# A graph-transformer layer on one core: a new order for the stage that counts edges, x2's low halves moved from VectorE to GpSimd, and another way to sum shift times W1

## The chip, the cores and the metric

The kernel runs on one core of one Trainium2 chip. The metric is the device time of one execution in microseconds; the median of several runs is given. One further execution was taken with the hardware profiler, and all rows come from that one.

## The reference, cut to what matters

N = 1250 rows of D = 1024, E = 20000 edges. `xn` is the layer norm of `x`; three parts are added to `x`.

```python
xn = layernorm(x)
# gnn: h = xn @ W; e = exp(-leaky_relu(al[src] + ar[dst])); per source: sum(e * h[dst]) / sum(e); elu
# mix: x2 = layernorm(xn) * ln1_g + ln1_b;  q, k, v = x2 @ wq + bq, x2 @ wk + bk, x2 @ wv + bv   (16 heads of 64)
#      qp, kp = cos/sin of the projected q, k;  attn = qp (kp^T v);  xa = xn + attn @ wo + bo
#      z = layernorm(xa) * ln2_g + ln2_b;  mix = xa + relu(z @ w1 + b1) @ w2 + b2
x = x + gnn + mix
x = x + bitlinear_ffn(layernorm(x))        # ternary weights, rounded activations
```

## The kernel before, in words

All matmuls that need fp32 accuracy are three fp32r matmuls of split operands: a high half (ScalarE rounds it) and a low half (the rest, by a subtraction), and the products lo x hi, hi x lo, hi x hi are added in PSUM. The 1250 rows are 10 tiles of 125.

The program is five stages with a barrier between them. The change touches three.

**The front**, `count_and_second_norm`. It counts the edges between each destination and each source: 160 chunks of 125 edges sorted by destination, 20 windows of 125 keys (a key is a destination and a half of the sources). For each window VectorE writes for every chunk that touches it a one-hot row of sources, `hot_s` (L474, 125x628), and one of keys, `hot_k` (L476, 125x125), and TensorE multiplies them (L575, two matmuls of 314 columns) into the window's counts. The chunks of the windows, as counted from the one-hots between the rows of L590, are 39, 18, 12, 12, then 9 for each of windows 4 to 9, 6, 9, and 6 for each of windows 12 to 19: 198 in all. Three slots of one-hots are used in a ring: VectorE waits (`s_used`) until TensorE is through with a slot. A small matmul with zeros (L590) closes a window, ScalarE copies its counts out of PSUM (`keep_counts`, L342), and TensorE may start window t only when window t-2 was copied.

Between the windows the same engines make x2, the second layer norm of x, transposed. ScalarE takes the statistics of all 10 tiles (L329, L333), GpSimd works out the factors in a chain of small operations (L293 to L321), and then per tile: ScalarE normalises (L347), TensorE turns eight 125x128 blocks (L537), ScalarE applies gain and bias from PSUM (L358, eight operations), ScalarE rounds to `x2_hi` (L363), and VectorE subtracts to get `x2_lo` (`keep_lo`, L453). One tile is done after each of windows 1 to 10. `first_run` (L554) then starts the value product of the first head pair (three thirds V0, V1, V2 of about 416 rows, 24 matmuls each) and half of the first third of the keys (K0, 12 matmuls), 6 or 9 matmuls after each window from window 6 on.

**The stage behind it**, `linear_attention_and_node_features`. TensorE starts with the other half of K0 and the whole of K1 (`key_run`, L1681), turns the values (L1707), waits for the projection matrix that GpSimd prepares (`s_prep`, L1182 to L1189), then forms phases (L1723), K2, and enters a loop over eight head pairs.

**The projection**, `project_attention`. TensorE multiplies the attention with wo, tile by tile (`products`, L2161, 48 matmuls of 512 columns a tile, p_o alternating between two places). Behind tiles 0 and 1 it sums shift times W1: 4 x 8 fp32 products with a moving operand of one column (L2172). ScalarE and VectorE split W1 (L2055, L2131), ScalarE scales x (`residual`, L2025), GpSimd adds `bo` (L2076), VectorE adds (`add`, L2107) and so frees p_o, and the attention of the next tile is loaded, rounded (L129) and subtracted (L133).

## Time and profile before

| | |
|---|---|
| median of 3 runs | 1197.4 us (1196.35 to 1198.54) |
| the profiled execution | 1196.34 us, its span 1194.2 us |
| TensorE matmul busy | 1143.5 us (96% of the span) |
| VectorE / ScalarE / GpSimd busy | 744.5 / 706.9 / 326.1 us |
| the front (0 to the first matmul of the next stage) | 142.36 us |
| mean granted TensorE clock | 0.991 |

The time of the execution is 2.1 us more than the span, which is what lies around the first and the last instruction. The profiled execution is 1.1 us under the median. In the table by stages TensorE is busy all the time outside the front and the seams of the stages, so what happens elsewhere counts only where TensorE waits for it.

### The profile page before, as it was taken

To read this page: it belongs to the slowest core of one execution; us is meant where nothing else is said; L and a number is where in the kernel's file an instruction comes from. 1 tells how busy PE (TensorE), PEld (TensorE's weight loads), DVE (VectorE), ACT (ScalarE), POOL (GpSimd) and SP (SyncE) were. 2 spreads that over 40 slices of the span, in tenths; PEclk is the share of its full clock that TensorE was granted. 3 is DMA by queue.
4 is the path that set the end of the run, shared out by engine and by line. 5 is a ranking of instruction groups with operands and counts; after the bars stand their busy time and mean duration, and the time that the engine had idled before them with its cause. 6 is when DMAs were issued, how large, how long until landed. Compare 5 with 4: busy or idle time off the path is not lost. (4 is left out here: it accounts for less than half of the span.)

```text
span 1194.2 us, 19300 instructions
## 1 busy us (share of the span) xinstructions
PE 1143.5 (96%) x6673; PEld 1007.8 (84%) x6673; DVE 744.5 (62%) x1291; ACT 706.9 (59%) x1080; POOL 326.1 (27%) x294
## 2 busy tenths in 40 slices
PE   4899899999999999999899999999999999999997
PEld 2456699999999999999778878999988888887784
DVE  7998645655656556666774777777764222655646
ACT  8696287777787877777875343333344432554554
POOL 1300133424242424242122110666624331211100
PEclk9999999999999999999999999999997999999999
DMA  9001220202020202020537467233253323612103
GB/s 231 17 27 33 69 54 2 74 0 74 0 74 0 74 0 74 0 74 12 185 123 232 144 198 221 51 91 90 80 193 103 104 74 117 193 35 70 35 1 103
DMA packets 73893, 99.46 MB, mean 83 GB/s; under 512 B 27561, under 2 KB 54985, under 8 KB 73326
## 3 DMA queue, kind: packets, MB, share of 16 engines
q1 hardware_dynamic: 70378, 86.11, 25.8%
q0 software_dynamic: 3456, 12.58, 3.5%
q8 instruction: 35, 0.57, 0.2%
q14 instruction: 24, 0.19, 0.1%
HBM read 77.04 MB, written 21.63 MB: 83 GB/s over the span
## 5 line engine op out<-in xcount | busy, mean ns | idle before, releaser
L1178 POOL TENSOR_TENSOR cos_sin_lo<-cos_sin,cos_sin_hi 125x1024 fp32r<-125x1024 f32 (+1 forms) x40 | 95.7, 2392 | 224.2 <-ACT cos_sin_hi L1290 224.2
L1681 PE MATMUL rows_in_psum<-x,mix_hi_q 128*128 128x416 f32 (+1 forms) x384 | 104.0, 352 | 0.0
L1681 PE MATMUL rows_in_psum<-x,mix_hi_k 128*128 128x416 f32 (+1 forms) x376 | 101.8, 352 | 0.0
L879 PE MATMUL rows_in_psum<-h_hi,a_lo 125*125 125x342 f32 x300 | 96.4, 321 | 4.9 <-POOL a_lo L712 3.0
L1785 PE MATMUL rows_in_psum<-x,xt_hi 128*125 128x512 f32 x320 | 100.7, 396 | 0.0
L575 PE MATMUL rows_in_psum<-hot_s,hot_k 125*125 125x314 bf16 x396 | 88.5, 329 | 12.6 <-DVE hot_k L476 11.5
L879 PE MATMUL rows_in_psum<-h_lo,a_hi 125*125 125x342 f32 x300 | 95.7, 319 | 0.0
L879 PE MATMUL rows_in_psum<-h_hi,a_hi 125*125 125x342 f32 x300 | 95.7, 319 | 0.0
L1681 PE MATMUL rows_in_psum<-x,mix_hi_v 128*128 128x416 f32 (+1 forms) x336 | 91.3, 353 | 0.0
L575 PEld LDWEIGHTS rows_in_psum<-hot_s,hot_k 125*125 125x125 bf16 x396 | 42.1, 140 | 57.0 <-DVE hot_k L476 55.7
L1290 ACT ACTIVATE cos_sin_hi<-cos_sin 125x1024 fp32r<-125x1024 f32 (+1 forms) x80 | 83.7, 1047 | 8.3 <-PE rows_in_psum L1763 6.6
L474 DVE TENSOR_SCALAR hot_s<-iota_s,ends 125x628 bf16<-125x628 f16 x198 | 75.4, 381 | 10.5 <-PE rows_in_psum L575 6.4
L1513 DVE TENSOR_SCALAR whole_turns<-rows_in_psum 125x512 f32<-125x512 f32 (+1 forms) x80 | 54.6, 682 | 39.9 <-PE rows_in_psum L1733 37.7
L2161 PE MATMUL rows_in_psum<-wo_rest,at_hi 128*125 128x512 f32 x280 | 76.7, 396 | 0.0
L1275 ACT ACTIVATE cos_sin<-part_turn 125x512 f32<-125x512 f32 (+1 forms) x80 | 50.0, 625 | 44.0 <-DVE part_turn L1515 43.1
L1681 PEld LDWEIGHTS rows_in_psum<-x,mix_hi_q 128*128 128x128 f32 x384 | 72.1, 188 | 0.7
L1681 PEld LDWEIGHTS rows_in_psum<-x,mix_hi_k 128*128 128x128 f32 x376 | 70.7, 188 | 0.6
L1785 PEld LDWEIGHTS rows_in_psum<-x,xt_hi 128*125 128x125 f32 x320 | 59.5, 186 | 13.7
L1785 PE MATMUL rows_in_psum<-x,xt_lo 128*125 128x512 f32 x160 | 65.4, 409 | 5.2 <-DVE x L1523 5.1
L1681 PE MATMUL rows_in_psum<-x,mix_lo_k 128*128 128x416 f32 (+1 forms) x188 | 66.4, 353 | 2.4 <-PEq L162 2.4
L1519 DVE TENSOR_TENSOR cos_sin_lo<-cos_sin,cos_sin_hi 128x1000 fp32r<-128x1000 f32 (+1 forms) x40 | 63.1, 1579 | 8.5 <-ACT cos_sin_hi L1290 8.0
L1681 PE MATMUL rows_in_psum<-x,mix_lo_q 128*128 128x416 f32 (+1 forms) x192 | 67.7, 353 | 0.3 <-DVE xt_lo L1541 0.3
(344 smaller groups left out, 3093.2 us busy)
## 6 DMA issues: line engine op xcount, KB each, us to landing
x_in<-in_x_dram SPq DMA_DIRECT2D x31, 448.0 KB
attn_dram<-attn_t SPq DMA_DIRECT2D x8, 625.0 KB, 4.1
at_in<-attn_dram SPq DMA_DIRECT2D x10, 500.0 KB, 4.7
x_in<-gnn_dram SPq DMA_DIRECT2D x10, 448.0 KB
mix_in_v<-in_L_mix_wv_dram SPq DMA_DIRECT2D x8, 512.0 KB, 6.1
mix_in_k<-in_L_mix_wk_dram SPq DMA_DIRECT2D x8, 512.0 KB, 4.8
mix_in_q<-in_L_mix_wq_dram SPq DMA_DIRECT2D x8, 512.0 KB, 6.9
f_in<-in_L_ffn_w_gate_dram POOLq DMA_DIRECT2D x8, 512.0 KB, 4.5
```

What stands on the lines that cost most here:

```text
L474: dve.tensor_scalar(hot_s[:, slot, :], iota_s[:], ends[:, at, 0:1].rearrange("p a b -> p (a b)"), None, ALU.is_equal)
L575: last = pe.matmul(p_cnt[0:T, t % TURNS, n, 0:w], hot_k[:, slot, 0:T], hot_s[:, slot, a:a + w], start=start, stop=(stop and n == 0))
L879: last = pe.matmul(p_o[0:T, i % 2, n, 0:H_COLS], stationary(left, i, d), right[:, d, cols], start=(d == 0 and m == 0), stop=(d == NT - 1 a ...
L1178: pool.tensor_tensor(full(cs_lo, k), full(cs, k), f32(full(cs_hi, k)), ALU.subtract).then_inc(s_cslo[0], 1)
L1275: act.activation(step_view(cs, k, 1), rows(part, k), ACT.Sin, scale=TWO_PI)
L1290: act.activation(full(cs_hi, k), full(cs, k), ACT.Copy).then_inc(s_cshi, 1)
L1513: dve.tensor_scalar(flat(whole, k), flat(p_p, k), MAGIC, -MAGIC, ALU.add, ALU.add).then_inc(s_whole, 1)
L1519: dve.tensor_tensor(full(cs_lo, k), full(cs, k), f32(full(cs_hi, k)), ALU.subtract).then_inc(s_cslo[1], 1)
L1681: last = pe.matmul(p_w[:, n, 0:w], left[which][:, k, :], right[:, k, a:a + w], start=(k == 0 and m == 0), stop=(k == K8 - 1 and m == 2))
L1785: last = pe.matmul(p_h(i)[:, n, :], left[i % 2][:, k, :], right[:, k, n * 512:(n + 1) * 512], start=(k == 0 and m == 0), stop=(k == K8 - 1 ...
L2161: last = pe.matmul(p_o[i % 2][0:T, n, :], left[i % 2][:, k, :], right[:, n * 512:(n + 1) * 512], start=(k == 0 and m == 0), stop=(k == K8 ...
```

## The change

1. The one-hots get six slots, three for even and three for odd windows. The first three chunks of a window go to its own three slots, and only the chunks behind them wait, each for the chunk three before it. A window is closed by two matmuls with zeros instead of one. The tables of edges lie in x2's place.
2. The factors of the layer norm are worked out for tiles 0 to 3 and then for 4 to 9, both by GpSimd.
3. `x2_lo` of all ten tiles is subtracted by GpSimd in place of VectorE.
4. Tiles are turned after windows 0 (two), 1 to 5, 7, 8, 9; tiles 1, 3, 5 use another pair of PSUM banks. ScalarE's order follows.
5. Five whole runs lie in the front: V0, K0, V1, V2, K1, nine matmuls after each of windows 6 to 18 and three after window 19. VectorE keeps k_lo of K0 (`keep_key`). The next stage starts with turning the values and K2.
6. In the projection VectorE forms shift times W1 summed over its eight blocks (eight operations of 128x512, two each behind `add` of tiles 1 to 4), and TensorE multiplies the sum with a column of ones (4 products of one column) behind tile 5. The attention of tile 2 is loaded at the start and that of later tiles two ahead; `residual(1)` comes after W1's high halves, `add(0)` after the first two low halves.

```diff
-        AFTER = {w: (w - 1,) if 1 <= w < 1 + NT else () for w in range(WINDOWS)}
-        FIRST_WINDOWS = 2
-
-        RUNS = {6: ((0, 0, 2),), 7: ((0, 2, 4),), 8: ((0, 4, 6),), 9: ((0, 6, 8),), 10: ((1, 0, 2),), 11: ((1, 2, 5),), 12: ((1, 5, 8),),
-                13: ((2, 0, 3),), 14: ((2, 3, 6),), 15: ((2, 6, 8),), 16: ((3, 0, 2),), 17: ((3, 2, 4),)}
-        VALUES_KEPT = {10: 0, 13: 1, 16: 2}
-        KEYS_LOW = 14
+        FIRST_TILES = 4
+        OTHER_BANKS = (1, 3, 5)
+        TURNED = {0: (0, 1), 1: (2,), 2: (3,), 3: (4,), 4: (5,), 5: (6,), 7: (7,), 8: (8,), 9: (9,)}
+
+        V0, V1, V2, K0, K1 = (VALUE, 0), (VALUE, 1), (VALUE, 2), (KEY, 0), (KEY, 1)
+        RUN_BANK = {V0: 0, K0: 1, V1: 0, V2: 0, K1: 1}
+        RUNS = {6: ((V0, 0, 3),), 7: ((V0, 3, 6),), 8: ((V0, 6, 8), (K0, 0, 1)), 9: ((K0, 1, 4),), 10: ((K0, 4, 7),),
+                11: ((K0, 7, 8), (V1, 0, 2)), 12: ((V1, 2, 5),), 13: ((V1, 5, 8),), 14: ((V2, 0, 3),), 15: ((V2, 3, 6),),
+                16: ((V2, 6, 8), (K1, 0, 1)), 17: ((K1, 1, 4),), 18: ((K1, 4, 7),), 19: ((K1, 7, 8),)}
+        ENDED = {8: V0, 11: K0, 13: V1, 16: V2}
+        DONE_AT = {V0: 1, K0: 2, V1: 3, V2: 4, K1: 5}
+        KEYS_KEPT = 12
+        VALUES_LOW, KEYS_LOW = 4, 8
...
+            def factors(at, first, past):
+                cols = slice(first, past)
+                var, rstd, rstd2 = core.var[:, cols], core.rstd[:, cols], core.rstd2[:, cols]
+                pool.wait_ge(s_stat, 3 * past)
...
+            factors(0, 0, FIRST_TILES)
+            factors(RSTD_STEPS, FIRST_TILES, NT)
+            for i in range(NT):
+                pool.wait_ge(s_hi, i + 1)
+                cols = slice(i * T, (i + 1) * T)
+                pool.tensor_tensor(x2_lo[:, :, cols], x2[:, i % 2], f32(x2_hi[:, :, cols]), ALU.subtract).then_inc(s_lo, 1)
...
-            for t in range(FIRST_WINDOWS):
-                if t == 1:
-                    act.wait_ge(s_rstd, RSTD_STEPS)
-                    for i in range(2):
-                        normalise(i)
+            act.wait_ge(s_rstd, RSTD_STEPS)
+            for i in range(FIRST_TILES):
+                normalise(i)
+            keep_counts(0)
+            act.wait_ge(s_gb, 1)
+            affine(0)
+            affine(1)
+            keep_counts(1)
+            mix_high(VALUE)
+            affine(2)
+            keep_counts(2)
+            act.wait_ge(s_rstd, 2 * RSTD_STEPS)
+            for t in range(3, 7):
+                normalise(t + 1)
+                affine(t)
                 keep_counts(t)
-                if t == 0:
-                    for which in range(3):
-                        act.wait_ge(core.mix_loaded[which], 16)
-                        act.activation(core.mix_hi[which][:], core.mix_in[which][:], ACT.Copy).then_inc(core.mix_hi_ready[which], 1)
-            act.wait_ge(s_gb, 1)
-            for t in range(FIRST_WINDOWS, WINDOWS):
-                for i in AFTER[t - 1]:
-                    if i + 2 < NT:
-                        normalise(i + 2)
-                    affine(i)
-                if t in VALUES_KEPT:
-                    keep_values(VALUES_KEPT[t])
+            mix_high(KEY)
+            normalise(8)
+            affine(7)
+            keep_counts(7)
+            normalise(9)
+            affine(8)
+            keep_counts(8)
+            affine(9)
+            keep_run(V0)
+            keep_counts(9)
+            mix_high(QUERY)
+            keep_counts(10)
+            for t in range(11, WINDOWS):
                 keep_counts(t)
+                if t in ENDED:
+                    keep_run(ENDED[t])
...
-            def keep_lo(i):
-                dve.wait_ge(s_hi, i + 1)
-                cols = slice(i * T, (i + 1) * T)
-                dve.tensor_tensor(x2_lo[:, :, cols], x2[:, i % 2], f32(x2_hi[:, :, cols]), ALU.subtract).then_inc(s_lo, 1)
...
-                    def onehots(count, chunk, slot):
-                        dve.wait_ge(s_used, count)
+                    def onehots(chunk, slot):
                         at = bass.ds(chunk, 1)
                         dve.tensor_scalar(hot_s[:, slot, :], iota_s[:], ends[:, at, 0:1].rearrange("p a b -> p (a b)"), None,
                                           ALU.is_equal)
                         dve.tensor_scalar(hot_k[:, slot, 0:T], iota_k[:, t, 0:T], ends[:, at, 1:2].rearrange("p a b -> p (a b)"),
                                           None, ALU.is_equal).then_inc(s_hot, 1)
-
-                    onehots(dve.snap(done, min_val=0, max_val=DONE_MOST) + 1, first, 0)
+                    own = t % 2 * HOT
+                    dve.wait_ge(s_used, dve.snap(past_windows, min_val=0, max_val=DONE_MOST) + HOT)
+                    dve.reg_mov(past_windows, done)
+                    for j in range(HOT):
+                        onehots(first + j, own + j)
+                    dve.reg_add(done, done, HOT)
                     with dve.Fori(first + HOT, past, HOT) as g:
-                        before = dve.snap(done, min_val=0, max_val=DONE_MOST)
+                        before = dve.snap(done, min_val=HOT, max_val=DONE_MOST)
                         for j in range(HOT):
-                            onehots(before + j + 2, g + j, (j + 1) % HOT)
+                            dve.wait_ge(s_used, before + (j + 1))
+                            onehots(g + j, own + j)
                         dve.reg_add(done, done, HOT)
-                    before = dve.snap(done, min_val=0, max_val=DONE_MOST)
-                    for j in range(1, HOT):
-                        onehots(before + j + 1, first + j, j)
-                    dve.reg_add(done, done, HOT)
                 window_onehots(0)
                 dve.wait_ge(s_vt, 1)
                 dve.tensor_copy(core.cols[:], p_cols[:, 0:COLUMN_COUNT]).then_inc(s_gb, 1)
-                window_onehots(1)
-                for t in range(2, WINDOWS):
-                    if t == 3:
+                for t in range(1, WINDOWS):
+                    window_onehots(t)
+                    if t == VALUES_LOW:
                         mix_low(VALUE)
                     if t == KEYS_LOW:
                         mix_low(KEY)
-                    for i in AFTER[t - 2]:
-                        keep_lo(i)
-                    window_onehots(t)
+                    if t == KEYS_KEPT:
+                        keep_key(K0)
...
+                before = [n for n in range(i) if (n in OTHER_BANKS) == (i in OTHER_BANKS)]
                 for half in range(2):
-                    if i:
-                        pe.wait_ge(s_x2, 2 * i - 1 + half)
+                    if before:
+                        pe.wait_ge(s_x2, 2 * before[-1] + half + 1)
+                    elif i in OTHER_BANKS and half == 1:
+                        pe.wait_ge(s_gb, 1)
...
-                    else:
-                        pe.wait_ge(core.values_kept, n + 1)
+                    pe.wait_ge(s_lo, (a + w - 1) // T + 1)
+                    if run == V0:
+                        pe.wait_ge(s_x2, 2 * OTHER_BANKS[-1] + 2)
+                    elif run == K1:
+                        pe.wait_ge(core.keys_kept, 1)
+                    elif which == VALUE:
+                        pe.wait_ge(core.values_kept, n)
...
-                    chunk(pe.snap(done, min_val=0, max_val=DONE_MOST) + 1, 0, start=True)
+                    own = t % 2 * HOT
+                    before = pe.snap(done, min_val=0, max_val=DONE_MOST)
+                    for j in range(HOT):
+                        chunk(before + (j + 1), own + j, start=(j == 0))
+                    pe.reg_add(done, done, HOT)
                     with pe.Fori(first + HOT, past, HOT):
-                        before = pe.snap(done, min_val=0, max_val=DONE_MOST)
+                        before = pe.snap(done, min_val=HOT, max_val=DONE_MOST)
                         for j in range(HOT):
-                            chunk(before + j + 2, (j + 1) % HOT)
+                            chunk(before + (j + 1), own + j)
                         pe.reg_add(done, done, HOT)
-                    before = pe.snap(done, min_val=0, max_val=DONE_MOST)
-                    for j in range(1, HOT):
-                        chunk(before + j + 1, j, stop=(j == HOT - 1))
-                    pe.reg_add(done, done, HOT)
-                    pe.matmul(p_cnt[0:T, t % TURNS, 1, 0:2], zeros[:], zero_rows[:, 0:2], start=False, stop=True).then_inc(s_tile, 1)
+                    for n in range(2):
+                        last = pe.matmul(p_cnt[0:T, t % TURNS, n, 0:2], zeros[:], zero_rows[:, 0:2], start=False, stop=True)
+                    last.then_inc(s_tile, 1)
                 count_window(0)
                 pe.wait_ge(core.vectors_loaded, 16 * len(COLUMNS))
                 pe.transpose(p_cols[:, 0:COLUMN_COUNT], core.vectors[:], ident[0:COLUMN_COUNT, 0:COLUMN_COUNT]).then_inc(s_vt, 1)
-                for t in range(1, WINDOWS):
-                    count_window(t)
-                    for i in AFTER.get(t, ()):
-                        transposes(i)
+                for t in range(WINDOWS):
+                    if t:
+                        count_window(t)
                     for part in RUNS.get(t, ()):
                         first_run(*part)
+                    for i in TURNED.get(t, ()):
+                        transposes(i)
...
-            key_run(0, 0, half, K8)
             transpose_v(0, 0)
-            key_run(0, 1)
+            key_run(0, 2, 0, 3)
             transpose_v(0, 1)
             pe.wait_ge(s_prep, 5)
             key_phases(0, 0)
-            key_run(0, 2, 0, half)
+            key_run(0, 2, 3, 6)
             transpose_v(0, 2)
             key_phases(0, 1)
-            key_run(0, 2, half, K8)
...
             core.load_wo(sp, K8 - 1)
+            core.load_attention(sp, 2, 0)
             core.move(sp, core.gnn_dram[NT - 2], core.attended[:, 0, :], core.gnn_stored[0])
             core.load_x(sp, 0, 0)
             core.move(sp, bo, spread(inp["L0_mix_bo"], T), s_bo)
@@ -1999,14 +2050,17 @@
                 sp.wait_ge(s_wolo, 3 + n)
                 sp.dma_start(raw[:, 2 + n, :].rearrange("p (a f) -> p a f", a=2),
                              inp["L0_mix_w1"][n * 256:(n + 1) * 256, :].rearrange("(a p) f -> p a f", p=128)).then_inc(s_raw[2 + n], 16)
+            sp.wait_ge(s_alo, 2)
+            core.load_attention(sp, 3, 1)
             sp.wait_ge(s_gnn, 1)
             core.move(sp, core.gnn_dram[LAST], gnn, core.gnn_stored[LAST % 2])
             core.load_x(sp, 1, 1)
             for i in range(2, NT):
-                sp.wait_ge(s_alo, i - 1)
                 sp.wait_ge(s_x1, i - 1)
-                core.load_attention(sp, i, i % 2)
                 core.load_x(sp, i, i % 2)
+                if i + 2 < NT:
+                    sp.wait_ge(s_alo, i + 1)
+                    core.load_attention(sp, i + 2, i % 2)
...
             residual(0)
-            residual(1)
+            attention_hi(2)
             for k in range(K8):
                 act.wait_ge(s_raw[2 + k // 2], 32)
                 act.activation(core.w1_hi[:, k, :], w1_raw(k), ACT.Copy, scale=g2[:, k:k + 1]).then_inc(s_whi, 1)
-                if k == K8 // 2:
-                    attention_hi(2)
+            residual(1)
             stats(0)
...
-            add(0)
+            def shift_times_w1(k):
+                if k == 0:
+                    dve.tensor_scalar(shift_sum[:], w1_raw(k), b2c[:, k:k + 1], None, ALU.mult).then_inc(s_shift, 1)
+                else:
+                    dve.wait_ge(s_shift, k)
+                    dve.scalar_tensor_tensor(shift_sum[:], w1_raw(k), b2c[:, k:k + 1], shift_sum[:], ALU.mult, ALU.add).then_inc(s_shift, 1)
+
+            core.attention_lo(dve, 2)
             for k in range(K8):
+                if k == 2:
+                    add(0)
                 dve.wait_ge(s_whi, k + 1)
                 dve.scalar_tensor_tensor(core.w1_lo[:, k, :], w1_raw(k), g2[:, k:k + 1], f32(core.w1_hi[:, k, :]), ALU.mult,
                                          ALU.subtract).then_inc(s_wlo, 1)
-                if k == K8 // 2:
-                    core.attention_lo(dve, 2)
-            dve.wait_ge(s_c, 1)
-            dve.tensor_tensor(core.c1[:], p_c, b1c, ALU.add).then_inc(s_ck, 1)
             for i in range(2, NT):
                 if i > 2:
                     core.attention_lo(dve, i)
                 add(i - 1)
+                if i in (2, 3, 4, 5):
+                    shift_times_w1(2 * i - 4)
+                    shift_times_w1(2 * i - 3)
+                if i == 6:
+                    dve.wait_ge(s_c, 1)
+                    dve.tensor_tensor(core.c1[:], p_c, b1c, ALU.add).then_inc(s_ck, 1)
                 if i == 8:
...
             products(0, first=True)
             products(1)
-            for n in range(W1_PARTS):
-                pe.wait_ge(s_raw[2 + n], 32)
-            pe.wait_ge(s_hp, 1)
-            for f in range(F4):
-                for k in range(K8):
-                    last = pe.matmul(p_c[:, f:f + 1], w1_raw(k)[:, f * 128:(f + 1) * 128], b2c[:, k:k + 1], start=(k == 0),
-                                     stop=(k == K8 - 1))
-            last.then_inc(s_c, 1)
+            def sum_of_shift():
+                pe.wait_ge(s_hp, 1)
+                pe.wait_ge(s_ones, 1)
+                pe.wait_ge(s_shift, K8)
+                for f in range(F4):
+                    last = pe.matmul(p_c[:, f:f + 1], shift_sum[:, f * 128:(f + 1) * 128], ones[:], start=True, stop=True)
+                last.then_inc(s_c, 1)
...
             for i in range(2, NT):
                 products(i)
+                if i == 5:
+                    sum_of_shift()
```

## Rows read from the trace of the kernel before

**Rows 1.** The page: granted TensorE clock in 40 slices, tenths of full speed.

```profile
PEclk9999999999999999999999999999997999999999
```

**Rows 2.** Groups of instructions, 0 to 330 us: count | busy us, mean ns | idle before.

```profile
L474 DVE TENSOR_SCALAR hot_s<-iota_s,ends 125x628 bf16<-125x628 f16 x198 | 75.4, 381 | 10.5 <-PE rows_in_psum L575 6.4 <-issue 3.0
...
L453 DVE TENSOR_TENSOR x<-x_rows,x 128x1000 fp32r<-128x1000 f32 x10 | 12.0, 1200 | 3.1 <-ACT x L363 3.1
...
L457 DVE TENSOR_TENSOR mix_lo_v<-mix_in_v,mix_hi_v 128x1024 fp32r<-128x1024 f32 x1 | 1.2, 1222 | 0.0
```

**Rows 3.** Timeline of the front: start us, duration us, engine, line, operation.

```profile
46.88 0.14 PEld L590 LDWEIGHTS rows_in_psum<-zero_rows,zeros 125*125 125x125 bf16 x1
...
61.23 0.84 PEld L537 LDWEIGHTS rows_in_psum<-ident,x_rows 125*128 125x128 f32 x8
...
97.00 0.14 PEld L590 LDWEIGHTS rows_in_psum<-zero_rows,zeros 125*125 125x125 bf16 x1
```

**Rows 4.** Timeline of the front, windows 18 and 19.

```profile
133.13 0.14 PEld L590 LDWEIGHTS rows_in_psum<-zero_rows,zeros 125*125 125x125 bf16 x1
...
134.33 0.86 PEld L575 LDWEIGHTS rows_in_psum<-hot_s,hot_k 125*125 125x125 bf16 x6
...
135.11 0.38 DVE L474 TENSOR_SCALAR hot_s<-iota_s,ends 125x628 bf16<-125x628 f16 x1 [0.30 <-PE rows_in_psum L575]
...
136.91 0.14 PEld L590 LDWEIGHTS rows_in_psum<-zero_rows,zeros 125*125 125x125 bf16 x1
...
139.65 0.14 PEld L590 LDWEIGHTS rows_in_psum<-zero_rows,zeros 125*125 125x125 bf16 x1
```

**Rows 5.** GpSimd's groups, shapes apart: the same subtraction elsewhere.

```profile
L1178 POOL TENSOR_TENSOR cos_sin_lo<-cos_sin,cos_sin_hi 128x1000 fp32r<-128x1000 f32 x16 | 37.6, 2350 | 108.1 <-ACT cos_sin_hi L1290 108.1
```

**Rows 6.** Timeline of GpSimd's factor chain, without and beside one-hots.

```profile
36.82 0.21 POOL L300 TENSOR_SCALAR first_rstd<-roots 125x10 f32<-125x10 f32 x1
...
39.97 2.05 POOL L293 TENSOR_TENSOR rstd<-var,minus_half 125x10 f32<-125x10 f32 x1
...
44.26 0.38 DVE L474 TENSOR_SCALAR hot_s<-iota_s,ends 125x628 bf16<-125x628 f16 x1
44.32 0.39 POOL L300 TENSOR_SCALAR first_rstd<-roots 125x10 f32<-125x10 f32 x1
...
44.73 0.38 DVE L474 TENSOR_SCALAR hot_s<-iota_s,ends 125x628 bf16<-125x628 f16 x1
```

**Rows 7.** Timeline at 861 us: GpSimd and VectorE, both with two SBUF inputs.

```profile
861.40 3.38 POOL L716 TENSOR_TENSOR x_in<-x_in,b 125x1024 f32<-125x1024 f32 x1
...
862.45 3.39 DVE L133 TENSOR_TENSOR at_lo<-at_in,at_hi 128x1000 fp32r<-128x1000 f32 x1
```

**Rows 8.** Timeline of the start of the second stage.

```profile
142.36 0.43 PE L1681 MATMUL rows_in_psum<-x,mix_lo_k 128*128 128x418 f32 x1 [2.41 <-PEq L162]
...
144.98 0.43 PE L1681 MATMUL rows_in_psum<-x,mix_lo_k 128*128 128x416 f32 x1
...
148.07 0.46 POOL L1189 TENSOR_TENSOR proj_both<-proj_hi 128x128 fp32r<-128x128 f32 x1
...
149.87 0.36 PE L1723 MATMUL rows_in_psum<-proj_hi,k_lo 128*125 128x256 f32 x1
```

**Rows 9.** TensorE's timeline in the projection, and a stretch of it.

```profile
899.68 11.55 PE L2172 MATMUL rows_in_psum<-columns,raw_weights 128*128 128x1 f32 x64
911.09 1.20 PE L2161 MATMUL rows_in_psum<-wo_first,at_lo 128*125 128x512 f32 x2
...
924.39 0.63 PE L2161 MATMUL rows_in_psum<-wo_first,at_lo 128*125 128x512 f32 x2
```

**Rows 10.** Stages of 2 us: busy us (count) of PE, PEld, DVE, ACT, POOL, granted clock, DMA share, GB/s.

```profile
904.00:906.00 2.00, 2.00 (x11) 2.00 (x11) 2.00 (x3) 2.00 (x4) 0.55 (x1) 0.50 0.16 57
```

**Rows 11.** Timeline of the projection ahead of tile 2.

```profile
888.53 0.63 PE L2161 MATMUL rows_in_psum<-wo_first,at_lo 128*125 128x512 f32 x2
...
892.41 2.40 POOL L2079 TENSOR_TENSOR rows<-rows,x_in 125x1024 f32<-125x1024 f32 x1 [20.97 <-DVE rows L2127]
```

158 lines of the change are left out of this document (89 added, 69 removed).

## The prediction

> **What bounds the kernel now.** The page's shares come first: TensorE has work in 96% of the span, so the other engines count only where TensorE waits for them. Such places are the front (0 to 142.36 us, [rows 8]) and, in another way, 902 to 915 us, where the granted clock is at half speed [rows 1, 10]. In the front I read the groups [rows 2] and then the timeline. A pair of one-hots starts 0.47 us behind the pair before (44.26 and 44.73, [rows 6]), and 198 pairs are 93 us of the 123 from the first pair to the last; the ten subtractions of `x2_lo` are 12.0 us of VectorE's time [rows 2]. The rest is a ring of waits: three chunks ahead, TensorE eats them at 0.29 us each (0.86 us for three, [rows 4]), and the fourth pair starts 0.78 us after TensorE's start (134.33 to 135.11). So a window of six chunks with six matmuls of a run before it takes 3.78 us (133.13 to 136.91), where VectorE alone would need 2.8. Windows 2 to 9 end 50.1 us after window 1 (46.88 to 97.00, [rows 3]), windows 10 to 19 take 42.65 us more [rows 3, 4].
>
> **The front without GpSimd's share.** A matmul of a run takes 0.193 us: 24 of them and three short transposes (0.25 us) lie between 144.98 and 149.87 [rows 8].
> Up to the end of window 1: two tiles are turned ahead of window 1 (2 x 0.84 us, [rows 3]), while VectorE copies the columns and fills three slots; I take +0.1 us.
> Windows 10 to 19: the fourth chunk of a window still waits for the first, now in its own slots, so six static slots don't shorten a window that TensorE enters late, and they fill during the run as the ring did. A window of six costs 3.78 us with six matmuls, + 3 x 0.193 for nine, + 0.14 for the second matmul with zeros = 4.5 us. Eight of these are 36.0; window 10 has the turning of tile 9 before it (+0.84) = 5.4; window 11 has three more chunks (+1.4) = 5.9. Sum 47.3 against 42.65: +4.7 us. The last three matmuls lie under ScalarE's copy.
> Windows 2 to 9 have 78 pairs, 36.7 us. Behind VectorE's last pair of a window TensorE needs 0.44 us for it, 0.28 for the zeros, 0.84 for a turned tile [rows 3] or 1.74 for nine matmuls or both, and 0.7 until the first new chunk's slot is free; VectorE fills 1.4 us of this with three pairs and waits out the rest: 0.9 us with a tile (five times), 1.8 with a run, 2.6 with both (twice). That is 11.5 us, in which the two `mix_low` (1.2 us each, [rows 2]) lie. Sum 48.2, against 50.1: -1.9.
> So the front alone is +2.9 us; it holds 36 matmuls more (6.9 us). The split factors let ScalarE normalise as soon as its statistics are done, but VectorE, which starts window 1 when it did, paces these windows: I give them nothing more. `keep_key` (0.65 us) falls into a wait.
>
> **GpSimd's subtractions.** One takes 2.35 us for 128x1000 [rows 5] against 1.20 on VectorE. Off VectorE they save nothing beyond the sum above, which has none of them. The question is whether VectorE can write one-hots meanwhile. Where both engines run operations with two inputs in SBUF they exclude each other: VectorE's `at_lo`, 1.20 us alone, shows 3.39 beside GpSimd's 3.38, and ends 1.06 us after GpSimd does [rows 7]. One-hots have one tensor input. But GpSimd's operations on ten columns, 0.21 us alone, take 0.39 when issued just behind a `hot_s`, and end 0.07 us after it does [rows 6]. So one-hots keep GpSimd out; I take it that GpSimd keeps them out too. Against it stands that the power operation (2.05 us, on ten numbers) stops no one-hot; it hardly touches memory, so it doesn't decide.
> Bounds for ten: nothing (no exclusion), or 10 x 2.35 = 23.5 us. Nine fall into windows 2 to 9, 21.2 us; the tenth lies in a later wait. If all VectorE's waits cover holds, the stretch is 36.7 + 2.4 + 21.2 = 60.3; if none does, 36.7 + 11.5 + 21.2 = 69.4. The low half comes when ScalarE has just rounded the tile, that is while VectorE makes the next window, so the cover is small but not zero, and a blocked window also delays the next tile: I take 64, which is +14 on 50.1 and +15.9 on the 48.2. The front becomes 0.1 + 13.9 + 4.7 = +18.7 us.
>
> The Trainium skill ("SBUF — State Buffer", SBUF: two separate sides) says that the shared port pair is an exclusive lock, held for the whole instruction, between GpSimd and a VectorE operation in a 2-port mode or with two SBUF inputs. By that rule the one-hots are blocked and the front is +18.7; without it +2.9. The small operations agree with it, the other direction no row here shows.
>
> **The second stage.** It loses 12 matmuls of K0 and 24 of K1 (6.9 us). Before, phases start at 149.87, 7.5 us behind its first matmul [rows 8]. After, TensorE has only the turned values and nine matmuls of K2 (2.9 us) ahead of `s_prep`, which comes 6.2 us in (148.07 + 0.46) whatever TensorE does. It idles 3.3 us, then has 15 matmuls instead of 24: 1.3 + 1.7 = 3.0 us won of 6.9. The idle time may cost some clock: I take -2.5 (bounds -1 and -3). The phases start 1.3 us earlier and lose a short queue on VectorE, so the chain to the first `accumulate_kv` keeps up.
>
> **The projection.** The 64 instructions of shift times W1 take 11.4 us (899.68 to 911.09, [rows 9]) and the clock is at 0.50 from 902 on [rows 10]; tile 2 then takes 13.3 us (911.09 to 924.39) against 11.15 of tile 1 (888.53 to 899.68, [rows 9, 11]). Removed: 11.4 + 2.15 = 13.5. Added: eight instructions at 0.19 = 1.5 behind tile 5; too few, I think, to lose the clock. VectorE's eight sums (0.75 us each at most) lie under products of 11.15 us a tile. New wait: tile 2 needs `at_lo(2)` and `add(0)`. GpSimd is busy till 894.8 with the last node tile [rows 11], so `at_lo(2)` ends at 896.0, `bo` is added by 898.4, two low halves of W1 (0.75 each) and `add(0)` (1.2) follow: 901.1, 1.5 us behind the end of tile 1. Covered fully it is 0; if W1's loads, now behind 512 KB more, come late, 3. Sum: -13.5 + 1.5 + 1.5 = -10.5 (bounds -9 and -12).
>
> **Sum.** +18.7 - 2.5 - 10.5 = +5.7 us. The profiled execution, 1196.3, becomes 1202.0; it lies 1.1 under the median, so the median becomes 1203.
>
> **Rivals.**
> A, one-hots are not held up (the exclusion runs only one way, or GpSimd gives the port back between bursts): 2.9 - 2.5 - 10.5 = -10.1, 1187 us. For it: the power operation. Against it: 0.39 us instead of 0.21 [rows 6]. It decides as soon as a subtraction costs VectorE less than about 1.0 us: 10.1 us over ten.
> B, GpSimd starves instead: the one-hots follow each other so closely that a subtraction gets in only when VectorE waits. Low halves come late, ScalarE waits for them two tiles on, V0 and V1 begin late; some 5 us more than A: 1192. Against it: in rows 6 GpSimd gets in behind the very one-hot it met.
> C, nothing is covered, and a blocked window delays tile, copy and next window in turn: 69.4 for windows 2 to 9, +5.4: 1208 to 1211 with a late tile 2.
> D, the change does not do what it should in the projection, since the clock falls in the waits before tile 2 or at the column of ones: 4 us back, 1207.
> Slots that let VectorE run far ahead would have to lift the wait of the fourth chunk, and the code keeps it.
>
> **How the numbers follow.** The forecast with C and D as its worse ends has 0.70 (forecast 0.50, C 0.12, D 0.08), A 0.20, B 0.10. The forecast's own range is 1197 to 1208. Over all cases, 1185 to 1211 leaves under 2 in 10 out: some of A's lower side and of C's upper. 0.2% is 2.4 us, about what a measurement of this kernel tells from no change. Slower: most of 0.70, 0.63. Same: 0.07, the forecast's low end. Faster: A, B, 0.30.
>
> **What would show it.** GpSimd's ten subtractions at 2.4 to 2.7 us; beside each a gap or a one-hot of over 2 us on VectorE. Window 1 ends near 47, window 9 near 111, window 19 near 158; in A near 95 and 142. From window 12 on, 4.5 us a window. TensorE idle about 3 us ahead of the first phases. No clock at 0.50 behind tile 1, tile 2 starting 12.5 us behind the start of tile 1. I am wrong if one-hots keep their 0.47 us beside a subtraction, or if windows shorten in the second half.

## The result, and the profile after

Median 1207.7 us (1206.4 to 1208.9) against 1198.0 of the kernel before on the same chip: ratio 1.0083, 95% interval 1.0063 to 1.0104, **slower**. The profiled executions have spans of 1204.6 and 1194.2 us, +10.4, and this is where they come from (each number is a start on TensorE, after less before):

| | after | before | difference |
|---|---|---|---|
| first matmul of the second stage | 165.00 | 142.36 | +22.6 |
| first matmul of attention | 214.40 | 193.69 | +20.7 |
| projection, tile 0 | 897.00 | 877.31 | +19.7 |
| projection, tile 1 | 909.58 | 888.53 | +21.0 |
| projection, tile 3 | 933.85 | 924.39 | +9.5 |

So the front lost 22.6 us, the second stage gave 2.9 back, the projection 9.3 (the stage behind it starts 10.4 late).

**The front.** Groups of the changed kernel from 17 to 170 us, with busy time and mean ns, and the idle time before them. They answer to [rows 2]; `hot_s` is L518, `hot_k` L520, GpSimd's subtraction L342. In all rows `[2.15 <-DVE hot_k L520]` means that the engine was idle for 2.15 us before this instruction, until VectorE's `hot_k` was done:

```profile
L518 DVE TENSOR_SCALAR hot_s<-iota_s,ends 125x628 bf16<-125x628 f16 x197 | 79.6, 404 | 29.2 <-PE rows_in_psum L621 26.9 <-issue 1.1
L520 DVE TENSOR_SCALAR hot_k<-iota_k,ends 125x125 bf16<-125x125 f16 x197 | 61.1, 310 | 0.0
L342 POOL TENSOR_TENSOR x<-x_rows,x 128x1000 fp32r<-128x1000 f32 x10 | 24.0, 2404 | 55.4 <-ACT x L384 55.4
```

The one-hots are busy for 140.7 us instead of 125.9, and VectorE waits nearly three times as long for TensorE. The timeline of VectorE, GpSimd and TensorE in window 1 shows the first part of it, two subtractions in a row:

```profile
44.77 4.58 POOL L342 TENSOR_TENSOR x<-x_rows,x 128x1000 fp32r<-128x1000 f32 x2
...
44.96 2.13 DVE L520 TENSOR_SCALAR hot_k<-iota_k,ends 125x125 bf16<-125x125 f16 x1
47.00 0.37 DVE L518 TENSOR_SCALAR hot_s<-iota_s,ends 125x628 bf16<-125x628 f16 x1
47.14 0.29 PEld L621 LDWEIGHTS rows_in_psum<-hot_s,hot_k 125*125 125x125 bf16 x2 [2.15 <-DVE hot_k L520]
...
47.30 2.11 DVE L520 TENSOR_SCALAR hot_k<-iota_k,ends 125x125 bf16<-125x125 f16 x1
49.32 0.37 DVE L518 TENSOR_SCALAR hot_s<-iota_s,ends 125x628 bf16<-125x628 f16 x1
```

A `hot_k` of 0.25 us takes 2.13, as long as the subtraction that started just ahead of it, and TensorE's weight load waits 2.15 us for it. Between 44 and 113 us nine one-hots take over 1 us, one beside each of the first nine subtractions. The mean of 2404 ns is more than a subtraction takes beside one-hots (2.1 to 2.3 us), since two of the ten show 3.3 us. Their records start up to 0.1 us ahead of VectorE's `mix_low`, which has two inputs in SBUF, while a `hot_k` still runs, and end 2.0 us behind it, so it was `mix_low` that went first:

```profile
75.09 3.29 POOL L342 TENSOR_TENSOR x<-x_rows,x 128x1000 fp32r<-128x1000 f32 x1 [7.89 <-ACT x L384]
75.17 1.22 DVE L492 TENSOR_TENSOR mix_lo_v<-mix_in_v,mix_hi_v 128x1024 fp32r<-128x1024 f32 x1
```

The ends of the windows (the weight loads of the matmuls with zeros: windows 1, 2, 9, 10, 11, 12, 18 and 19) answer to [rows 3, 4]:

```profile
52.40 0.49 PEld L636 LDWEIGHTS rows_in_psum<-zero_rows,zeros 125*125 125x125 bf16 x2
58.93 0.24 PEld L636 LDWEIGHTS rows_in_psum<-zero_rows,zeros 125*125 125x125 bf16 x2
...
113.82 0.24 PEld L636 LDWEIGHTS rows_in_psum<-zero_rows,zeros 125*125 125x125 bf16 x2
120.56 0.24 PEld L636 LDWEIGHTS rows_in_psum<-zero_rows,zeros 125*125 125x125 bf16 x2
127.75 0.25 PEld L636 LDWEIGHTS rows_in_psum<-zero_rows,zeros 125*125 125x125 bf16 x2
132.06 0.25 PEld L636 LDWEIGHTS rows_in_psum<-zero_rows,zeros 125*125 125x125 bf16 x2
...
157.83 0.25 PEld L636 LDWEIGHTS rows_in_psum<-zero_rows,zeros 125*125 125x125 bf16 x2
162.14 0.25 PEld L636 LDWEIGHTS rows_in_psum<-zero_rows,zeros 125*125 125x125 bf16 x2
```

Up to the end of window 1 the front is +5.5 us late (52.40 against 46.88), windows 2 to 9 take 61.4 (50.1), windows 10 to 19 48.3 (42.65), of which the last eight 4.3 each. The clock fell too (0.77 is a mean over its two levels). Busy times by stretch (TensorE, weight loads, VectorE, ScalarE, GpSimd; then granted clock, DMA share, GB/s); before, the stretch 60 to 90 had 27.23 us of matmuls and a clock of 1.00:

```profile
60.00:90.00 30.00, 22.86 (x106) 14.33 (x104) 25.53 (x78) 20.87 (x46) 8.39 (x4) 0.77 0.07 21
90.00:120.00 30.00, 26.07 (x137) 18.07 (x136) 22.96 (x69) 16.11 (x35) 7.61 (x3) 0.94 0.06 17
```

The low clock has a price of its own, and window 10 shows it. No one-hot of this window is held up, but the ninth subtraction (111.32) left TensorE idle for 2.2 us at the end of window 9, and the run and the turned tile behind it, 114 to 118 us, go mostly at the lower level. The window takes 6.7 us, where experiment 4 below, with no subtraction on GpSimd and a clock of 1.00 in this part, takes 5.2 for the same work:

```profile
112.00:114.00 2.00, 0.40 (x4) 0.37 (x5) 2.00 (x4) 0.00 (x0) 1.49 (x1) 1.00 0.27 78
114.00:116.00 2.00, 2.00 (x10) 1.90 (x9) 0.92 (x5) 0.00 (x0) 0.00 (x0) 0.61 0.00 0
116.00:118.00 2.00, 2.00 (x10) 1.84 (x9) 0.00 (x0) 0.00 (x0) 0.00 (x0) 0.54 0.00 0
```

**The second stage** (TensorE's timeline, answers to [rows 8]) waits for `proj_both` ahead of its first phases, and its nine matmuls of K2 before that took 3.0 us (165.32 to 168.33) where nine take 1.7, the granted clock being at 0.50 (1.2 GHz) from 166 to 168:

```profile
165.00 0.56 PE L1754 MATMUL rows_in_psum<-ident,v_t 128*125 128x128 f32 x3 [1.85 <-PEq L163]
...
171.25 0.39 PE L1770 MATMUL rows_in_psum<-proj_hi,k_lo 128*125 128x256 f32 x1 [2.08 <-POOL proj_both L1236]
```

**The projection** (timeline, answers to [rows 9, 11]; the clock stays at 1.00 from 895 to 1015, against [rows 10]):

```profile
904.35 2.36 DVE L126 TENSOR_TENSOR wo_rest<-raw_weights,wo_rest 128x1024 fp32r<-128x1024 f32 x2 [1.80 <-DMA gnn_dram<-gnn]
...
905.63 0.72 PE L2226 MATMUL rows_in_psum<-wo_rest,at_hi 128*125 128x512 f32 x2 [0.54 <-DVE wo_rest L126]
...
909.01 0.73 PE L2226 MATMUL rows_in_psum<-wo_rest,at_hi 128*125 128x512 f32 x2 [0.34 <-DVE wo_rest L126]
...
922.21 0.71 PE L2226 MATMUL rows_in_psum<-wo_first,at_lo 128*125 128x512 f32 x2 [1.33 <-DVE rows L2161]
...
933.85 0.72 PE L2226 MATMUL rows_in_psum<-wo_first,at_lo 128*125 128x512 f32 x2 [0.34 <-DVE at_lo L134]
...
967.29 0.95 PE L2237 MATMUL rows_in_psum<-ones,shift_times_w 128*128 128x1 f32 x8
```

Tile 2 starts 12.6 us behind tile 1 (22.6 before). Two waits inside tile 0 are new: a low half of wo waited 1.80 us on VectorE until the node features were stored, and that store now stands in SP's queue behind the load of tile 2's attention.

### The profile page after: what moved, and what is told of

It reads as the page before. It is cut to its first block and busy times, and to the rows that moved or that the text cites. A ratio compares the mean times of both kernels' runs of the same rounds, so it can differ in the third digit from the quotient of the medians.

```text
span 1204.6 us, 19182 instructions
## 1 busy us (share of the span) xinstructions
PE 1140.0 (95%) x6637; PEld 1004.2 (83%) x6637; DVE 762.5 (63%) x1289; ACT 705.1 (59%) x1080; POOL 363.9 (30%) x331
## 5 line engine op out<-in xcount | busy, mean ns | idle before, releaser
L621 PEld LDWEIGHTS rows_in_psum<-hot_s,hot_k 125*125 125x125 bf16 x396 | 45.3, 146 | 65.4 <-DVE hot_k L520 62.7
L518 DVE TENSOR_SCALAR hot_s<-iota_s,ends 125x628 bf16<-125x628 f16 x198 | 80.0, 404 | 31.1 <-PE rows_in_psum L621 26.9
L1728 PE MATMUL rows_in_psum<-x,mix_hi_k 128*128 128x416 f32 (+1 forms) x352 | 97.2, 358 | 0.0
L1728 PEld LDWEIGHTS rows_in_psum<-x,mix_hi_k 128*128 128x128 f32 x352 | 67.4, 192 | 0.7
L1728 PEld LDWEIGHTS rows_in_psum<-x,mix_hi_v 128*128 128x128 f32 x336 | 63.1, 188 | 0.7
```

Of the source, the lines that this page charges most:

```text
L518: dve.tensor_scalar(hot_s[:, slot, :], iota_s[:], ends[:, at, 0:1].rearrange("p a b -> p (a b)"), None, ALU.is_equal)
L621: last = pe.matmul(p_cnt[0:T, t % TURNS, n, 0:w], hot_k[:, slot, 0:T], hot_s[:, slot, a:a + w], start=start, stop=False)
L1728: last = pe.matmul(p_w[:, n, 0:w], left[which][:, k, :], right[:, k, a:a + w], start=(k == 0 and m == 0), stop=(k == K8 - 1 and m == 2))
```

## The experiments

Each ratio is to the kernel before, on the same chip and in the same rounds (its medians there were 1197.5 to 1198.6 us). Differences between two experiments are differences of their medians, which partly come from different rounds.

**1. The low halves on VectorE again.** GpSimd's loop is taken out of the changed kernel:

```diff
+        LOW_BEHIND = {1: (0, 1), 2: (2,), 3: (3,), 4: (4,), 5: (5,), 6: (6,), 8: (7,), 9: (8,), 10: (9,)}
...
                     window_onehots(t)
+                    for i in LOW_BEHIND.get(t, ()):
+                        keep_lo(i)
```

> The changed kernel with the ten low halves subtracted by VectorE again, each behind the one-hots of the window after the one in which its tile was turned; everything else as changed. If VectorE's one-hots were held up by GpSimd's subtractions (my theory), no one-hot of over 1 us is left, the granted clock of the stretch 60 to 90 us goes back above 0.9, the front ends near 147 us instead of 165, and the time is about 1190 us (1187 to 1194). If it was the new order of windows, tiles and runs that cost the time (rival), the front still ends behind 158 us and the time is 1202 or more.

Measured: 1194.9 us, ratio 0.9978 (0.9969 to 0.9988). The second stage starts at 152.61, clock 0.94 from 60 to 90, no long one-hot:

```profile
L520 DVE TENSOR_SCALAR hot_s<-iota_s,ends 125x628 bf16<-125x628 f16 x197 | 74.6, 379 | 18.4 <-PE rows_in_psum L625 16.0 <-issue 0.9
L522 DVE TENSOR_SCALAR hot_k<-iota_k,ends 125x125 bf16<-125x125 f16 x197 | 49.9, 253 | 0.0
```

GpSimd's ten subtractions cost 12.8 us against the same ten on VectorE. But the front is still 10.3 us longer than before, where I had expected some 5, and the time is just above my range: the new order has a price of its own. Its window 0 ends 1.6 us late, windows 2 to 9 take 53.9 us (50.1 before) and windows 10 to 19 take 47.7 (42.65).

**2. The kernel before with the low halves on GpSimd**, nothing else changed.

> The kernel before with one edit: GpSimd subtracts the ten low halves. With the exclusion, one-hots of some 2.1 us stand beside the subtractions here too; each costs VectorE 2.1 us where it saved 1.2, and the late tile holds up TensorE: front +6 to +14 us, time 1203 to 1211. If the exclusion only costs in the new order, whose ScalarE works tighter (rival), or the old order's waits cover it, the front moves by under 2 us and the time is 1196 to 1200.

Measured: 1206.9 us, ratio 1.0083 (1.0063 to 1.0103). The same happens in the old order (one of ten such pairs in the timeline, one for each subtraction; the front ends 10.3 us later, the first matmul of attention comes 13.1 later):

```profile
60.37 2.13 POOL L325 TENSOR_TENSOR x<-x_rows,x 128x1000 fp32r<-128x1000 f32 x1 [3.33 <-ACT x L367]
60.42 2.14 DVE L475 TENSOR_SCALAR hot_k<-iota_k,ends 125x125 bf16<-125x125 f16 x1
```

**3. The kernel before with the new projection alone.**

> The kernel before with the changed projection alone. By the trace of the changed kernel this stage gave 9.3 us: time 1188 to 1190, no stretch at clock 0.50 behind tile 1. By my prediction 10.5: 1187. If the gain there depended on the state in which the stages before left the loads (rival), it is under 7 us: 1191 or more.

Measured: 1189.5 us, ratio 0.9943 (0.9926 to 0.9961). Tile 1 to tile 3 takes 24.3 us against 35.9. In its profile the clock is at 0.89 in the stretch 120 to 150 us, and the projection starts 1.6 us later than before.

**4. Experiment 1 with the load of tile 2 moved**:

```diff
-            core.load_attention(sp, 2, 0)
             core.move(sp, core.gnn_dram[NT - 2], core.attended[:, 0, :], core.gnn_stored[0])
             core.load_x(sp, 0, 0)
+            core.load_attention(sp, 2, 0)
```

> The same as the kernel with the lows on VectorE, but the load of attention tile 2 stands behind the store of the node features and the load of x instead of ahead of them. TensorE waited 0.9 us for the low halves of wo in tile 0, whose subtraction waited for that store. If the load ahead caused it, these two waits go and the time is about 1 us less than that of the kernel with the lows on VectorE; if not (rival), the waits stay, or tile 2 now starts later by as much.

Measured: 1193.2 us, ratio 0.9968 (0.9958 to 0.9978). The waits for `wo_rest` are gone, tile 2 waits 1.0 us instead of 1.3, and from tile 0 to the next stage it takes 117.3 us, 11.0 less than before. The load ahead of the store was the cause.

**5. GpSimd's subtractions in pieces.** In the changed kernel:

```diff
-                pool.tensor_tensor(x2_lo[:, :, cols], x2[:, i % 2], f32(x2_hi[:, :, cols]), ALU.subtract).then_inc(s_lo, 1)
+                for k in range(K8):
+                    last = pool.tensor_tensor(x2_lo[:, k, cols], x2[:, i % 2, k], f32(x2_hi[:, k, cols]), ALU.subtract)
+                last.then_inc(s_lo, 1)
```

> The changed kernel with each of GpSimd's ten subtractions cut into eight of 128x125. If an instruction of GpSimd holds VectorE's one-hots for its own length and lets go between two (my theory), the one-hots of 2.1 us go, those beside the pieces take 0.5 to 0.9 us, and VectorE loses the same sum of some 2 us a tile or a little less: the front ends within 4 us of 165, time 1203 to 1210. If the long stall in one piece was what cost (a window's end that comes late at one blow), short stalls are taken up by the waits for TensorE and the time falls below 1201. If GpSimd gets in only between one-hots that are never far apart (rival), the eight pieces need over 5 us a tile, the tiles come late and the time is above 1210.

Measured: 1196.6 us, ratio 0.9989 (0.9980 to 0.9999): 11.1 us less than the changed kernel. My expectation missed; the second of the three held. GpSimd's eight pieces and VectorE's one-hots in the same stretch of the timeline:

```profile
56.56 3.57 POOL L343 TENSOR_TENSOR x<-x_rows,x 128x125 fp32r<-128x125 f32 x8 [4.53 <-ACT x L386]
```

```profile
57.11 0.62 DVE L520 TENSOR_SCALAR hot_s<-iota_s,ends 125x628 bf16<-125x628 f16 x1
57.66 0.44 DVE L522 TENSOR_SCALAR hot_k<-iota_k,ends 125x125 bf16<-125x125 f16 x1
58.01 0.58 DVE L520 TENSOR_SCALAR hot_s<-iota_s,ends 125x628 bf16<-125x628 f16 x1
58.51 0.39 DVE L522 TENSOR_SCALAR hot_k<-iota_k,ends 125x125 bf16<-125x125 f16 x1
58.82 0.62 DVE L520 TENSOR_SCALAR hot_s<-iota_s,ends 125x628 bf16<-125x628 f16 x1
```

```profile
L520 DVE TENSOR_SCALAR hot_s<-iota_s,ends 125x628 bf16<-125x628 f16 x197 | 81.6, 414 | 22.5 <-PE rows_in_psum L623 20.4 <-issue 0.9
L522 DVE TENSOR_SCALAR hot_k<-iota_k,ends 125x125 bf16<-125x125 f16 x197 | 55.7, 283 | 0.0
```

The two engines take turns: a pair starts every 0.86 us instead of 0.46, a piece takes 0.45. The one-hots are still busy 12.7 us longer than in experiment 4 (137.3 against 124.6), against 16.1 in the changed kernel, but the waits before `hot_s` are 22.5 us, not 29.2. These two differences, 3.4 and 6.7, make 10.1 of the 10.3 us by which the front is shorter. Most of the price was not the held time but the waits behind a stall in one piece. The low clock went with these waits: it is 0.94 from 60 to 90 us, as in experiment 4, and not 0.77. How much of the 6.7 us is the stall and how much the clock behind it, these runs do not separate.

**6. Copies on GpSimd.** Experiment 4, with a copy of 125x1000 (one input) behind each rounding:

```diff
+            for i in range(NT):
+                pool.wait_ge(s_hi, i + 1)
+                pool.tensor_copy(xr[i][:, 0:K8 * T].rearrange("p (k n) -> p k n", k=K8), x2[0:T, i % 2]).then_inc(s_spare, 1)
```

> The kernel of the fourth experiment (lows on VectorE, load later) with ten copies of 125x1000 added on GpSimd, one behind each rounding of a tile, where the changed kernel has its subtractions; what they write is not used. The next tile but one waits for the copy, which in itself is no delay. If any operation of GpSimd on SBUF of that size holds up one-hots, the one-hots of over 1 us are back (a copy is some 1.1 to 2.2 us long), and the time is 4 to 12 us more: 1198 to 1205. If it takes an operation with two inputs on GpSimd's side, no one-hot is longer than 0.4 us and the time stays at 1192 to 1195.

Measured: 1200.8 us, ratio 1.0028 (1.0017 to 1.0039), 7.7 more than experiment 4, and eight one-hots take over 1 us. One input is enough on GpSimd's side too (five copies take some 1.0 to 1.1 us; the other five start just behind VectorE's own subtraction of 1.2 us, wait it out and show 2.06):

```profile
56.15 1.02 POOL L343 COPY x_rows<-x_rows 125x1000 f32<-125x1000 f32 x1 [8.22 <-ACT x L386]
```

```profile
56.19 1.04 DVE L527 TENSOR_SCALAR hot_k<-iota_k,ends 125x125 bf16<-125x125 f16 x1
```

**7 and 8. Six slots shared out another way**, in the new order (experiment 4) and in the old one (with the new projection): a second group of three written out ahead of the loop, in slots of its own.

> The kernel of the fourth experiment with the six slots shared out another way: the first three chunks of every window use slots 0 to 2, the others slots 3 to 5, and the second group of three is written out ahead of the loop, so that it waits only for the end of the window before and not for the first group of its own. In the windows of six chunks the wait of the fourth chunk (1.03 us from the third one-hot to the fourth, 0.46 without a wait) goes. If that wait set the length of these windows, each is 0.4 to 0.7 us shorter (4.3 to 3.6 to 3.9 us), windows 10 to 19 take 43 us in place of 47.7, and the time is 1185 to 1189. If VectorE only waits in another place (rival), they stay at 4.2 to 4.3 and the time at 1192 to 1194.

> The kernel before (its order of windows, tiles and runs, lows on VectorE, factors in one chain) with the new projection, the load of attention tile 2 behind the store, and the six slots shared out as in the seventh experiment. The projection gives 9 to 10 us; the windows with six matmuls behind them, 3.8 us each, lose the wait of the fourth chunk, some 0.5 us in eight windows, and windows 2 to 9 a part of their waits: 1181 to 1185. If slots give nothing in this order (rival), 1188 to 1190, as with the new projection alone.

Measured: 1198.1 us, ratio 1.0004 (0.9994 to 1.0014), and 1195.1, ratio 0.9976 (0.9966 to 0.9986); both slower than without. They tell nothing about slots: the loop runs at least once, so windows of six chunks had nine (223 and 224 one-hots of `hot_s` in place of 197).

**9 and 10. The same without that fault.** The second group stays in the loop. VectorE's wait (cut to what matters):

```diff
-                    own = t % 2 * HOT
-                    dve.wait_ge(s_used, dve.snap(past_windows, min_val=0, max_val=DONE_MOST) + HOT)
+                    if t:
+                        dve.wait_ge(s_used, dve.snap(past_windows, min_val=0, max_val=DONE_MOST) + 2 * HOT)
...
-                        onehots(first + j, own + j)
+                        onehots(first + j, j)
+                    dve.reg_mov(due, done)
                     dve.reg_add(done, done, HOT)
                     with dve.Fori(first + HOT, past, HOT) as g:
-                        before = dve.snap(done, min_val=HOT, max_val=DONE_MOST)
+                        before = dve.snap(due, min_val=0, max_val=DONE_MOST)
                         for j in range(HOT):
                             dve.wait_ge(s_used, before + (j + 1))
-                            onehots(g + j, own + j)
+                            onehots(g + j, HOT + j)
                         dve.reg_add(done, done, HOT)
+                        dve.reg_mov(due, done)
```

> The seventh experiment without its fault: there the loop behind the second group ran at least once, so that windows of six chunks had nine. Here the first three chunks use slots 0 to 2 and the loop uses slots 3 to 5, and the first turn of the loop waits only for the end of the window before. If the wait of the fourth chunk sets the length of the windows of six chunks, they take 3.7 to 3.9 us in place of 4.3, and the time is 1187 to 1190 against 1193.2 of the fourth experiment. If TensorE's own work and the hand-over at a window's start set it (rival), they stay at 4.2 or more and the time at 1192 to 1194.

> The eighth experiment without the same fault: the kernel before in its order of windows, tiles and runs, with the new projection (load behind the store) and with six slots shared out as in the ninth. With the wait of the fourth chunk gone the windows of six chunks with six matmuls of a run take 3.2 to 3.4 us in place of 3.8: time 1184 to 1187. If slots give nothing in this order either (rival), 1189 to 1191, as with the new projection alone (1189.5).

Measured: 1182.8 us, ratio 0.9876 (0.9857 to 0.9895), and **1179.3 us, ratio 0.9846 (0.9828 to 0.9865), faster than both kernels** and both below what I had expected. The wait of the fourth chunk set these windows. Experiment 4 has it between the third one-hot of a window and the fourth:

```profile
120.44 0.38 DVE L520 TENSOR_SCALAR hot_s<-iota_s,ends 125x628 bf16<-125x628 f16 x1
121.83 0.39 DVE L520 TENSOR_SCALAR hot_s<-iota_s,ends 125x628 bf16<-125x628 f16 x1 [0.85 <-PE rows_in_psum L625]
```

In experiment 9 VectorE writes six one-hots in a row, and the window is 3.5 us long instead of 4.3:

```profile
125.81 0.38 DVE L521 TENSOR_SCALAR hot_s<-iota_s,ends 125x628 bf16<-125x628 f16 x1 [1.05 <-PE rows_in_psum L628]
...
128.10 0.37 DVE L521 TENSOR_SCALAR hot_s<-iota_s,ends 125x628 bf16<-125x628 f16 x1
...
128.96 0.39 DVE L521 TENSOR_SCALAR hot_s<-iota_s,ends 125x628 bf16<-125x628 f16 x1 [0.32 <-PE rows_in_psum L628]
```

In experiment 10 the waits before `hot_s` fall to 4.1 us ([rows 2] have 10.5) and the second stage starts at 136.21 instead of 142.36; the projection gives 11.1 us more. Experiment 10 has the old order, with its one chain of factors and its shorter runs in the front, and is 3.5 us faster than experiment 9.

```profile
L477 DVE TENSOR_SCALAR hot_s<-iota_s,ends 125x628 bf16<-125x628 f16 x197 | 74.4, 378 | 4.1 <-PE rows_in_psum L580 2.7 <-issue 0.9
...
136.21 0.43 PE L1686 MATMUL rows_in_psum<-x,mix_lo_k 128*128 128x418 f32 x1 [2.38 <-PEq L162]
```

**11. The loop of window 0 moved in the program** (experiment 4 with eight small copies ahead of it). In the changed front each turn of this loop starts late by 0.16 to 0.21 us:

```profile
30.14 0.38 DVE L474 TENSOR_SCALAR hot_s<-iota_s,ends 125x628 bf16<-125x628 f16 x1
...
30.65 0.38 DVE L474 TENSOR_SCALAR hot_s<-iota_s,ends 125x628 bf16<-125x628 f16 x1
```

is the seam of a turn before (0.51 us, and 0.47 at every second turn), and after it is 0.68 at each:

```profile
30.80 0.38 DVE L518 TENSOR_SCALAR hot_s<-iota_s,ends 125x628 bf16<-125x628 f16 x1
...
31.48 0.38 DVE L518 TENSOR_SCALAR hot_s<-iota_s,ends 125x628 bf16<-125x628 f16 x1
```

> The fourth experiment with eight copies of 20x1 written ahead of VectorE's first window, which have no use: they only move the loop of window 0 by some instructions in VectorE's program. In the changed front the first hot_s of each turn of this loop starts 0.67 us behind the one before it, in the old front 0.51, with the same instructions in the loop and no wait between; 11 turns make the 1.7 us that window 0 ends later. If the place of the loop in the program decides, the 0.67 changes (to 0.5 or to something else) and window 0 ends up to 1.7 us earlier; if it comes from the loop itself or its slots (rival), it stays at 0.67 and window 0 ends 0.5 us later, by the copies.

Measured: 1193.1 us, ratio 0.9958 (0.9943 to 0.9973). The seams stay at 0.67 and window 0 ends at 38.0: moving the loop by eight instructions does nothing. Other distances were not tried. In experiments 9 and 10, whose loop takes its count from another register and writes other slots, the seam is 0.51 again and window 0 ends at 35.6 and 35.9. Which of the two does it stays open.

**12. Experiment 9 with the subtractions on GpSimd again**, each in one instruction.

> The ninth experiment (1182.8 us) with the ten low halves subtracted by GpSimd again, each in one instruction, as in the changed kernel. If the price of the exclusion is that VectorE stands still for 2.1 us a tile against 1.2 us for subtracting itself, plus what the late window costs behind it, slots do not help: one-hots of over 2 us stand beside most subtractions and the time is 1190 to 1196. If TensorE had waited mainly because three slots gave VectorE no lead, and six slots now cover the stall (rival), it is 1180 to 1185.

Measured: 1188.9 us, ratio 0.9927 (0.9911 to 0.9944). That lies just below the range of my theory: whole subtractions cost 6.1 us here, against 12.8 with the slots as changed, although the one-hots are held as long (140.1 us busy against 124.1 in experiment 9, +16.0). VectorE's waits for TensorE grow by 6.4 us, not by 11.5. So slots cover half of the price, and what stays is enough to lose against the subtraction on VectorE.

## Why the prediction was right, and where its sizes were off

The forecast was 1203 us, slower; 1207.7 came, inside the range, nearer to rival C's 1208 than to mine. Rival C's number came in another way than it said: it put 69.4 us into windows 2 to 9, and they took 61.4.

- **The exclusion is shown.** It holds in both orders (experiments 1 and 2), for one-hots with one input against a subtraction and against a copy (6). The small operations of [rows 6] were the right evidence. The Trainium skill ("SBUF — State Buffer", SBUF: two separate sides) says that whoever starts first keeps the shared port pair for the whole instruction; 2.13 us of `hot_k` beside a subtraction of about the same length, and turns of 0.45 us with pieces, agree. It says this of a VectorE operation in a 2-port mode or with two inputs in SBUF; in which mode the one-hots run, no row here shows. Who was first is not always to be read from the starts of the records: the `hot_k` of 2.19 us at 65.08 starts 0.01 us ahead of its subtraction. And one GpSimd operation does not fit: beside the power operation of 2.05 us on ten columns [rows 6] the one-hots of before keep their 0.38 and 0.25 us. Rival A fell with it. Rival B fell too: no whole subtraction waited out one-hots; the two of 3.3 us waited out a `mix_low`.
- **Up to the end of window 1: +0.1 forecast, +5.5 measured. This is the step that failed.** Two subtractions lie in window 1, not behind it, since the split factors let ScalarE round tiles 0 and 1, both turned ahead of this window, at 42.12 and 45.96 (before, it only begins to normalise tile 0 at 45.83): I had given the early factors nothing and put nine subtractions into windows 2 to 9, where there were seven. They hold VectorE 1.9 us each. The other 1.8 us lie in window 0, and 1.5 of them are the seams of eight turns of its loop (23.12 to 34.39 before, 23.50 to 36.27 after; experiment 11), which no row of before shows.
- **Windows 2 to 9: 64 forecast, 61.4 measured** (bounds 60.3 to 69.4), with seven subtractions. The form of this term was wrong, though, so that it came within 3 us with two subtractions fewer is in part luck. I took held time less what waits cover. Experiments 4, 5 and 12 show another sum. VectorE's own account is even: over the front it is held for 16.1 us, and 11.9 us of subtractions and 4.5 us of waits for ScalarE ahead of them are gone. What costs is that VectorE waits 11.5 us more for TensorE, which was starved and starts late. These sum to 11.2 of the 12.7 us between experiment 4 and the changed kernel. The granted clock of 0.77, which I had not forecast, is in these waits, in a share that stays open. Open is also how the stretch divides between my 48.2 without subtractions and what they add: no run has them on neither engine. With the ten on VectorE (experiment 4) windows 2 to 9 take 54.3 us and the whole front is 9.9 us longer than before, where my sum without any was +2.9.
- **Windows 10 to 19: 47.3 forecast, 48.3 measured.** A window of six takes 4.3 us (4.5 forecast), windows 10 and 11 take 6.7 and 7.2 (5.4 and 5.9). The tenth subtraction, in window 11, holds up no one-hot for over 1 us, and experiment 4 takes 7.2 there too; window 10 is the one with the low clock. That the fourth chunk waits for the first, so that a window of six is as long as its sum says, was right, and experiment 9 shows what this wait costs: 0.8 us a window, 6.4 of the 10 us by which it is faster than experiment 4. Another 2.3 us of them lie in window 0.
- **The second stage: -2.5 forecast, -1.9 at the first matmul of attention, -2.9 at its end.** TensorE idled 2.1 us, not 3.3, because its matmuls ahead ran at the low clock.
- **The projection: -10.5 forecast, -9.3 measured.** Tile 2 started 12.6 us behind tile 1 (12.5 forecast) and waited 1.33 us (1.5), the clock stayed at full level, so rival D fell. What I missed is 1.4 us in tile 0. I named the 512 KB ahead of W1's loads, but not the store of the node features in the same queue, and wo's low halves wait for that store. Without it the stage gives 11.0 (experiment 4).

The sum of the forecast's terms was +5.7. +3.9 in the front (22.6 for 18.7), -0.4 in the second stage and +1.2 in the projection make the +10.4 that came.

## What to carry to other kernels

A subtraction moved from VectorE to GpSimd is not off VectorE: any one-hot that meets it stands still for its length, and what costs is the engine behind, which here starved at one blow and then ran at the lower clock. Where it must be on GpSimd, cut it into pieces of a few tenths of a microsecond, and give VectorE slots ahead. With six slots, ask for every wait which chunk frees the slot: here the same six gave 10 us more when the second group of three had slots of its own in every window.

## What the runs showed of the hardware that I had not expected

- Cutting one GpSimd subtraction of 2.1 us into eight pieces made it 3.6 us long beside one-hots and the kernel 11.1 us faster (experiment 5).
- An operation of one input on 125x1000 on GpSimd, 1.02 us, holds a `hot_k` for 1.04 us (experiment 6).
- The same loop body on VectorE had seams of 0.51 or 0.67 us with no wait shown (experiments 9 and 11), and moving it by eight instructions changed nothing. The cause stays open.
- A GpSimd subtraction that started just ahead of a two-input subtraction of VectorE waited it out (3.29 us instead of 2.1) and then held the next `hot_s` for 2.25 us.
